# Maxima scheduled around long products, an earlier and wider first router, and a reordered last routing stage

## What was changed

In the second attention, maxima pairs come from one running list. An item with a projection or an output has one or two more of them, set before and after the long product, and named later items have one fewer. In the first router the loads are issued by the stage before; the gate's weights are padded with zeros to 32 columns, and 8 products of 512 tokens write four column tiles, which are copied and turned back by 8 transposes. In the last stage the logits come first and the transposes later, among the products of the expert limits; the fallback products that stood among the limits come behind them; three of the five products with the one-hot matrix go from VectorE to GpSimd.

```diff
         block = ctx.enter_context(nc.Block())
+        if issue:
+            @block.sync
+            def _(sp):
+                issue(sp)
 
...
     PROJECT = [(x, c) for x in ("ka", "ct", "x", "y") for c in range(2)]
-    AT = {}
+    AT, SKIP = {}, set()
     for b in range(1, B):
         for k, (x, c) in enumerate(PROJECT):
             AT[(b - 1) * NG + k // 4, (1, 3, 9, 11)[k % 4]] = (x, b, c)
+            SKIP.add(((b - 1) * NG + k // 4, (5, 7, 13, 15)[k % 4]))
     for b in range(B - 1):
+        SKIP |= {((b + 1) * NG + g, i) for g in (2, 3) for i in (5, 8)}
         AT[(b + 1) * NG + 2, 2] = ("out", b, 0)
...
 
-                if n >= NGR:
-                    return
                 if u == 0:
...
                 maxima(0, u)
+            pairs = iter(range(HALF + LEAD, NGR * NPAIR))
+
+            def next_maxima():
+                v = next(pairs, None)
+                if v is not None:
+                    maxima(v // NPAIR, v % NPAIR)
+
             for n in range(NGR):
                 for i in range(NI):
                     if i in TURNS and 2 * n + 1 + TURNS.index(i) < 2 * NGR:
                         turn(2 * n + 1 + TURNS.index(i))
-                    s, key = 2 * i + HALF + LEAD, AT.get((n, i))
+                    key = AT.get((n, i))
                     follows = (n, i - 1) in AT
                     scores(n, i, 0)
                     if follows:
-                        maxima(n + s // NPAIR, s % NPAIR)
+                        next_maxima()
                     scores(n, i, 1)
-                    if not follows:
-                        maxima(n + s // NPAIR, s % NPAIR)
+                    if not follows and (n, i) not in SKIP:
+                        next_maxima()
                     if n + i:
                         values(n if i else n - 1, (i - 1) % NI)
+                    next_maxima()
                     if key and key[0] == "out":
                         output(key, 0, NG // 2)
+                        next_maxima()
+                        output(key, NG // 2, NG)
+                        next_maxima()
                     elif key:
                         product(key)
-                    maxima(n + (s + 1) // NPAIR, (s + 1) % NPAIR)
-                    if key and key[0] == "out":
-                        output(key, NG // 2, NG)
+                        next_maxima()
                     if n == NGR - 1 and i == KT + 1:
...
 
+def route_weights(nc, ctx, S):
+
+    W = S.route = State()
+    W.Wg, W.bias, W.number = [ctx.enter_context(nc.sbuf_tensor("r0_" + x, [D, n], F32)) for x, n in (("W", 32), ("bias", X), ("number", X))]
+    W.loaded = semaphore(nc, ctx, "r0_loaded")
+    W.count = 3
+
+
+def load_route_weights(sp, S, A):
+
+    W = S.route
+    sp.dma_start(W.Wg[:, :], A["Wgate"]).then_inc(W.loaded, 16)
+    sp.dma_start(W.number[:, :], A["number"].partition_broadcast(128)).then_inc(W.loaded, 16)
+    sp.dma_start(W.bias[:, :], A["gate_b"].partition_broadcast(128)).then_inc(W.loaded, 16)
+
+
 def route(nc, S, A, src, comb):
...
         def _(pe):
-            pe.wait_ge(loaded, 16 * NLOAD)
-            for t in range(NT):
-                last = pe.matmul(ps[:, t, :], src[:, t * 128:(t + 1) * 128], Wg[:, :], start=True, stop=True)
+            pe.wait_ge(loaded, 16 * W.count)
+            for c in range(2):
+                for b in range(B):
+                    last = pe.matmul(ps_x[32 * b:32 * b + 32, c, :], Wg[:, :], src[:, batch(b, c)], start=True, stop=True)
+                last.then_inc(made_across, 1)
+            for k in range(NT // B):
+                if k % 4 == 0:
+                    pe.wait_ge(kept_across, k // 4 + 1)
+                last = pe.transpose(ps[:, k, :], across[:, k * 128:(k + 1) * 128], S.ident[:, :])
             last.then_inc(made, 1)
...
         def _(act):
+            for c in range(2):
+                act.wait_ge(made_across, c + 1)
+                act.activation(across[:, c * CH:(c + 1) * CH], ps_x[:, c, :], ACT.Identity).then_inc(kept_across, 1)
             act.wait_ge(diff, 1)
...
 
-            dve.wait_ge(loaded, 16 * NLOAD)
+            dve.wait_ge(loaded, 16 * W.count)
             dve.wait_ge(made, 1)
-            link(dve.tensor_tensor(logits[:, :, :], ps[:, :, :], every(bias[:, :]), ALU.add))
+            for b in range(B):
+                dve.tensor_tensor(logits[:, b * 8:(b + 1) * 8, :], ps[:, :, 32 * b:32 * b + X], bias[:, :].unsqueeze(1).broadcast_to([128, 8, X]), ALU.add)\
+                   .then_inc(chain, 1)
+            n = B
+            dve.wait_ge(chain, n)
             for k in range(2):
...
                     t = 4 * q + i
-                    turned = pe.transpose(ps_t[q % 2][:, i * 128:(i + 1) * 128], S.hT[:, t:N:NT], S.ident[:, :])
-                    logit = pe.matmul(ps_y[0][:, t * X:(t + 1) * X], S.hT[:, t:N:NT], Wr[:, :], start=True, stop=True)
-                turned.then_inc(rows_turned, 1)
-                return logit
+                    last = pe.transpose(ps_t[q % 2][:, i * 128:(i + 1) * 128], S.hT[:, t:N:NT], S.ident[:, :])
+                last.then_inc(rows_turned, 1)
 
...
                 pe.wait_ge(elig_ready, e + 1)
-                pe.matmul(ps_t[1][:, e:e + 1], behind, count[:, e, NT - 1:NT], start=True, stop=True).then_inc(limited, 1)
+                pe.matmul(ps_y[1][:, e:e + 1], behind, count[:, e, NT - 1:NT], start=True, stop=True).then_inc(limited, 1)
 
             def invert(q):
+                if q == 0:
+                    pe.wait_ge(rows_kept, NT // 4)
+                    pe.wait_ge(weighted, NV - 2)
                 pe.wait_ge(hot_made, q + 1)
...
             pe.wait_ge(loaded, 32)
-            for q in range(NT // 4):
-                last = row_group(q)
+            for i in range(NT):
+                last = pe.matmul(ps_y[0][:, i * X:(i + 1) * X], S.hT[:, i:N:NT], Wr[:, :], start=True, stop=True)
             last.then_inc(routed, 1)
             pe.wait_ge(fb_loaded, 32)
             up(0, 0)
             up(0, 1)
-            pe.wait_ge(rows_kept, NT // 4)
+            row_group(0)
+            row_group(1)
+            for e in range(X):
+                limit_of(e)
+                if e + 2 < NT // 4:
+                    row_group(e + 2)
             up(1, 0)
             up(1, 1)
             pe.wait_ge(chain, 1)
             fb_down(0, 0)
-            limit_of(0)
             fb_down(0, 1)
-            limit_of(1)
-            up(2, 0)
-            limit_of(2)
-            up(2, 1)
-            limit_of(3)
-            fb_down(1, 0)
-            limit_of(4)
-            fb_down(1, 1)
-            limit_of(5)
-            up(3, 0)
-            limit_of(6)
-            up(3, 1)
-            limit_of(7)
-            fb_down(2, 0)
-            fb_down(2, 1)
-            up(4, 0)
-            up(4, 1)
-            fb_down(3, 0)
-            fb_down(3, 1)
+            pe.wait_ge(based, 1)
+            for k in range(1, 4):
+                up(k + 1, 0)
+                up(k + 1, 1)
+                fb_down(k, 0)
+                fb_down(k, 1)
             for q in range(NBLK):
...
 
+            act.wait_ge(bias_made, 1)
+            bend(0)
             for q in range(NT // 4):
                 keep_rows(q)
-            act.wait_ge(bias_made, 1)
-            bend(0)
-            bend(1)
             act.wait_ge(diff, 1)
             act.activation(e2[:, :], e2[:, :], ACT.Exp).then_inc(exped, 1)
+            bend(1)
             for k in range(len(ITEMS)):
...
             pool.memset(ones[:, :], 1.0).then_inc(set_, 1)
+            pool.wait_ge(matched, 1)
+            for v in range(2, NV):
+                pool.tensor_tensor(J[:, :, v, :], hot_j[:, :, :], V[:, v, :].unsqueeze(2).broadcast_to([128, KN, ST]), ALU.mult).then_inc(weighted, 1)
             pool.wait_ge(rows_stored, 16 * (NT // 4))
...
             link(dve.tensor_tensor(V[:, 4, :], rest_all, V[:, 3, :], ALU.subtract))
-            link(dve.tensor_tensor(hot_j[:, :, :], iota_b[:, 0:ST].unsqueeze(1).broadcast_to([128, KN, ST]),
-                                   j_b[:, :].unsqueeze(2).broadcast_to([128, KN, ST]), ALU.is_equal))
-            for v in range(NV):
+            dve.tensor_tensor(hot_j[:, :, :], iota_b[:, 0:ST].unsqueeze(1).broadcast_to([128, KN, ST]),
+                              j_b[:, :].unsqueeze(2).broadcast_to([128, KN, ST]), ALU.is_equal).then_inc(matched, 1)
+            dve.wait_ge(matched, 1)
+            for v in range(2):
                 link(dve.tensor_tensor(J[:, :, v, :], hot_j[:, :, :], V[:, v, :].unsqueeze(2).broadcast_to([128, KN, ST]), ALU.mult))
...
                     comb = half.enter_context(nc.sbuf_tensor("comb0", [3 * X, N], BF16))
-                    rmsnorm(nc, S, S.hT, xn, "ln2", "rms2")
+                    route_weights(nc, half, S)
+                    rmsnorm(nc, S, S.hT, xn, "ln2", "rms2", lambda sp: load_route_weights(sp, S, A))
                     route(nc, S, A, xn, comb)
...
```

(25 more changed lines are left out.)

## The computation

```python
# first layer, experts
logits = xf @ Wgate + expert_bias
topk_p, topk_i = jax.lax.top_k(softmax(logits), 2)
topk_p = topk_p / jnp.sum(topk_p, axis=-1, keepdims=True)
...
# second layer, attention
attn = softmax(einsum('bhqd,bhkd->bhqk', query, key) / scale)
out = einsum('bhqk,bhkd->bhqd', attn, value)
y = out.transpose(0, 2, 1, 3).reshape(b, s, d_model) @ Wo_w + Wo_b
...
# second layer, experts
scores, experts = jax.lax.top_k(softmax(xf @ Wr), 2)
y_fb = gelu(xf @ fw1 + fb1) @ fw2 + fb2
for e in range(8):
    assign = experts == e
    eligible = assign.any(-1) & ~fb_mask
    rank = cumsum(eligible) - 1
    keep = eligible & (rank < CAP)
    overflow = eligible & ~keep
    fb_mask = fb_mask | overflow
    y = where(overflow, y_fb, y)
    idx = nonzero(keep, size=CAP)
    y = y.at[idx].add((gelu(xf[idx] @ W1[e] + b1[e]) @ W2[e] + b2[e]) * w_e[idx])
```

## The kernel as it stood

| | before |
|---|---|
| time, median of 3 runs | 2147.85 us |
| profiled execution | 2157.23 us |
| its span | 2155.4 us |
| TensorE busy | 1844.5 us (86%) |
| VectorE busy | 1467.7 us (68%) |
| ScalarE busy | 1111.0 us (52%) |
| GpSimd busy | 651.5 us (30%) |
| granted TensorE clock, mean | 0.934 |

### Its profile

How to read it: one execution, slowest core, us unless ns; L and a number is a source line. 1 busy time by engine, 2 the same in 40 slices (tenths; PEclk the granted TensorE clock), 3 DMA queues, 4 the chain that set the end, 5 groups by cost and what they waited for, 6 DMA issues and landing times. The chain is left out here.

```text
span 2155.4 us, 33041 instructions
## 1 busy us (share of the span) xinstructions
PE 1844.5 (86%) x12115; PEld 675.2 (31%) x12115; DVE 1467.7 (68%) x3100; ACT 1111.0 (52%) x1383; POOL 651.5 (30%) x790
## 2 busy tenths in 40 slices
PE   7455899999999999998599868888888888887888
PEld 3123333333333333332433312112211211113556
DVE  5864666667666666763244588998998899973533
ACT  4302245444445444444224258878777778774422
POOL 0032454634544455412115012303412511010052
PEclk9776699999999999999599879999999999998889
DMA  4000001000000001000121001102101111003114
GB/s 126 0 1 1 1 2 22 12 12 12 12 12 13 12 12 22 12 12 12 23 104 65 15 21 55 43 32 68 52 29 37 51 57 36 27 22 110 52 33 134
DMA packets 59333, 74.14 MB, mean 34 GB/s; under 512 B 24468, under 2 KB 40980, under 8 KB 59044
## 3 DMA queue, kind: packets, MB, share of 16 engines
q1 hardware_dynamic: 57604, 68.35, 10.8%
q0 software_dynamic: 1280, 2.62, 0.4%
q10 hardware_dynamic: 288, 1.05, 0.1%
HBM read 46.22 MB, written 16.98 MB: 29 GB/s over the span
## 5 line engine op out<-in xcount | busy, mean ns | idle before, releaser
L1568 DVE TENSOR_REDUCE h_m_half<-h_ps_max 128x1 f32<-128x512 f32 x1024 | 635.4, 682 | 62.5 <-PE h_ps_max L1282 60.0
L1454 ACT ACTIVATE h_P<-h_ps_st 128x1024 f32<-128x1024 f32 x512 | 496.9, 1022 | 89.9 <-PE h_ps_st L1298 87.0
L940 ACT ACTIVATE l_P<-l_ps_st 128x1024 f32<-128x1024 f32 (+3 forms) x384 | 306.9, 809 | 291.6 <-PE l_ps_st L819 290.6
L819 PE MATMUL l_ps_st<-l_Q,l_K 64*128 64x512 f32 (+3 forms) x1536 | 330.5, 510 | 0.1
L1018 DVE CUSTOM_DVE_ANT_0 l_masked<-l_ps_t,l_mask 128x384 bf16<-128x384 f32 (+3 forms) x512 | 230.3, 487 | 79.5 <-PE l_ps_t L777 77.9
L1282 PE MATMUL h_ps_max<-h_K,h_Q 48*128 48x512 bf16 x1024 | 204.1, 394 | 91.9 <-DVE h_m_half L1568 90.2
L1308 PE MATMUL h_ps_o<-h_P,h_V 128*9 128x512 f32 x2048 | 268.4, 596 | 0.7 <-ACT h_P L1454 0.5
L1021 DVE TENSOR_REDUCE l_m_half<-l_ps_t 128x1 f32<-128x512 f32 x256 | 164.7, 685 | 97.0 <-PE l_ps_t L777 96.9
L989 POOL TENSOR_SCALAR_AFFINE_SELECT l_P<-l_P 128x256 f32<-128x256 f32 x256 | 103.4, 409 | 384.4 <-ACT l_P L940 383.9
L1298 PE MATMUL h_ps_st<-h_Q,h_K 51*128 51x512 bf16 x1024 | 169.0, 381 | 10.2 <-ACT h_P L1454 3.5
L1282 PEld LDWEIGHTS h_ps_max<-h_K,h_Q 48*128 48x128 bf16 x1024 | 50.3, 93 | 397.3 <-DVE h_m_half L1568 374.9
(11 more groups left out here) (381 smaller groups left out, 2300.1 us busy)
## 6 DMA issues: line engine op xcount, KB each, us to landing
h_inv<-inverse_sums SPq DMA_DIRECT2D x60, 128.0 KB, 2.7
y_rows<-zero SPq DMA_DIRECT2D x8, 512.0 KB, 4.9
h_b<-h_a SPq DMA_DIRECT2D x32, 128.0 KB, 2.0
c_W<-in_W SPq DMA_DIRECT2D x16, 256.0 KB, 6.0
c_back<-y_rows SPq DMA_DIRECT2D x16, 256.0 KB, 5.3
l_packed<-l_o SPq DMA_DIRECT2D x60, 64.0 KB
l_inv<-inverse_sums SPq DMA_DIRECT2D x60, 64.0 KB
k_parts<-h_parts SPq DMA_DIRECT2D x4, 768.0 KB, 4.4
```

Of the source, the lines that this page charges most:

```text
L819: last = pe.matmul(ps_st[x % 2][:, a, 0:w], K[n // NG % 2][rows, kt * 128:(kt + 1) * 128], Q[n % NQ][rows, c, p, q0 - c * CH:q0 - c * CH + ...
L940: act.activation(P[e % PR][:, :, 0:w], ps_st[slot["s", n, i, p] % 2][:, :, 0:w], ACT.Exp, scale=0.125).then_inc(consumed, 1)
L1454: act.activation(P[e % PR][:, :, :], ps_st[x % 2][:, :, :], ACT.Exp, scale=1.0 / 12.0).then_inc(consumed, 1)
L1568: dve.tensor_reduce(m_half[:, half, 2 * p + a, qt:qt + 1], ps_max[:, t % NB, :], AX.X, ALU.max, negate=True)\
```

## Measured

Faster: a run takes 1.3% less time than it did.

The kernel with the change takes 2120.78 us (median of 4 runs, 2119.39 to 2122.08) against 2147.9 us before (median of 4 runs, 2146.82 to 2149.98): 27.1 us or 1.3% less. The ratio is 0.9867, with a 95% interval of 0.9855 to 0.9880. It is faster, and the forecast of 2126 us lay 5 us above it.

The account below looks back on a forecast made before the run. The prediction took a serial chain to bound the first router, VectorE the second attention, and a nearly full TensorE the last stage. It summed 2147.85 - 11 - 9 - 2 = 2126 us, range 2110 to 2141.

Parts of the forecast that it names:

- First router, forecast 11 us: First router, a serial chain: earlier loads and column tiles take 12 us off, less 1 us for four additions.
- The loads: First router: issuing the loads a stage earlier removes 4 us of TensorE waiting and perhaps one more ahead.
- The tiles: First router: new products at 2.1 us a half, an eviction and four transposes, some 7 us instead of 14.
- The step that carried it: First router: four column tiles run side by side, 1.05 us for four in the second attention, 0.91 us for a single product.
- The four additions in place of one: First router: four additions replace one, all on the path, costing 1 us of the saving.
- Second attention, forecast 9 us: Second attention, paced by VectorE: more maxima at projection and output items, fewer later, gain 9 us.
- a fifth of the idle time: Second attention: perhaps a fifth of VectorE's 44 us idle at its maxima is gained, 9 us.
- Last stage, forecast 2 us: Last stage: masks come about 8 us sooner, but TensorE is nearly full, so 2 us are gained.
- the price set against it: Last stage: TensorE must still do the same fallback products, 1.82 or 3.63 us a half, after a sparse loop.
- The one-hot products are shared out, so VectorE's masks come sooner.: Last stage: with routing some 3 us sooner and limits not queued, sharing brings VectorE's masks about 8 us sooner.
- The other side: Last stage and second attention: half clock for some 15 us and starved VectorE eat the gain; 2155 us, slower 0.05.

## Looking back

### Why the prediction was right, and where its terms were off

The main cause of the 27.1 us is the sum of three separate savings, each on the path that sets the end. With one part alone in the old kernel the time fell by 9.7 us (first router), 11.6 us (second attention) and 4.1 us (last stage), 25.4 us together; stage by stage the traces give 12.1, 11 and 5 to 6 us. The forecast was 22 us, of which 11, 9 and 2; by the traces all three were too small.

- **First router, forecast 11 us.** Right, and for the reason given: loads, products and VectorE stand one behind the other. The loads were put at 5 us; issued a stage earlier, with the old products kept, they shorten the trace by 3.9 us and the time by 3.4 us. The one microsecond added to the 4 us that the profile showed was not there. The tiles were put at 7 us from the first product to the logits instead of 14; it became 5.5 us. The step that carried it, that four column tiles run side by side, was read from another stage's products and held: eight products in 3.64 us, at a granted clock of 0.50, at which a single one took 1.8 us. The four additions in place of one were priced at 1 us and cost 0.2 us. So the total came near partly because a term that was too large stands against two that were too cautious.
- **Second attention, forecast 9 us.** The mechanism was right: the saving is idle time of VectorE before its maxima, 62.5 us before and 48.9 us after over the whole stage. That it lay at the long products was right too: the gaps beside projections went from 24.5 to 1.6 us. The size, a fifth of the idle time, was a guess that no row gave, and that it came close is luck. What the forecast gave no number for is which items matter. With the new order at the output products alone the time fell by 3.9 us only, so the 24 projections carry more than the 6 outputs, although a single output is longer. And part is given back: the items with one pair fewer starve VectorE in turn, by some 16 us in all.
- **Last stage, forecast 2 us.** The direction was right and the term too small; 4.1 us were measured, 5 to 6 in the traces. The forecast said that about 8 us of TensorE are idle before VectorE's last mask and kept 2 of them, as the same fallback products had to follow a sparse loop. The idle time was as it said: in the old order TensorE waited 7.8 us for the first mask, and then the 64 products that invert the dispatch went at the pace of the masks, 8.8 us for all; in the new order all masks lie ready and they take 2.9 us. The step that was mis-sized is the price set against it, 6 of the 8 us. Up to the end of these products TensorE's idle time fell from 10.4 to 3.9 us, its busy time rose by 1.6 us, and they end 65.1 us after the stage's first product instead of 70.0. The stretch behind them hardly changed (88.7 us, against 88.8 to 90.2 in four traces of the old order). There the granted clock, 1.00 ahead of the wait, was 0.50 behind it, and the next four products took 4.4 to 5.1 us instead of 3.4; but little of it reaches the end: the step that needs the gathered rows began 7.8 to 8.6 us after the inverse products in the old order and 7.7 us after them in the new, where it waits for those rows.
- **"The one-hot products are shared out, so VectorE's masks come sooner."** The masks did come 8.5 us sooner in the stage (done 60.6 us after its first product instead of 69.1), as forecast, but the sharing has no part in it. With all five products back on VectorE the masks were done after 59.2 us, and the kernel took 2144.74 us against 2144.07 us with the sharing. What is left is the earlier routing, whose first step on VectorE comes 3.5 us sooner (14.1 us after the first product instead of 17.6), and the limits that no longer queue behind fallback products; no run has these two apart.
- **The other side, that the sparse limit loop keeps the clock at half for 15 us of fallback products, and that the skipped maxima starve VectorE as long as the products did.** Both happened at a smaller scale. In the loop the granted clock is 0.72 on average; the first four products behind it took 5.34 us instead of 3.43, about 2 us more, and over the whole run of fallback products it is 0.95. In the attention 16.3 us of gaps opened, and 29.9 us closed.
- **What the profile could mislead to.** The old profile's last stage was 167.8 us and the new one's 153.8 us, but 14 us are not the change's: the old stage took 158.3 to 160.2 us in the four other traces that have it. One pause of TensorE of 5.88 us, with slower products behind it, made the rest.

### What to carry to other kernels

Where two engines hand work to each other in a fixed order and both are near full, spread the feeding work around the long products and count both sides, the gaps that close and the ones that open where work was taken away; here the 24 shorter products were worth more than the 6 longest. Where an engine waits for results that come one by one, look what it could do meanwhile that depends on nothing: here the wait of 7.8 us and the trailing behind it went, and the clock of 0.50 that TensorE was left with. When one term of a saving is cut down for a price, work the price out as well. Before a stage's length is compared across two profiles, look at the same unchanged stage in a third.

### What the runs showed of the hardware

GpSimd's products and VectorE's slowed each other as if they took turns. In the kernel after, the first of VectorE's two products with the one-hot matrix starts with GpSimd's first and takes 1.49 us; the three operations of VectorE that follow take 3.51, 3.25 and 3.35 us where they take 1.50 us (the product) and 1.21 us (one of the eight masks behind it) alone, while GpSimd's three take 3.64, 3.58 and 3.32 us; how long they take alone no run shows:

```profile
2006.83 1.49 DVE L2530 TENSOR_TENSOR c_back<-c_hot_j,c_V 128x1280 bf16<-128x1280 bf16 x1
2006.87 3.64 POOL L2444 TENSOR_TENSOR c_back<-c_hot_j,c_V 128x1280 bf16<-128x1280 bf16 x1 [42.13 <-DVE c_hot_j L2526]
2008.35 3.51 DVE L2530 TENSOR_TENSOR c_back<-c_hot_j,c_V 128x1280 bf16<-128x1280 bf16 x1
2010.48 3.58 POOL L2444 TENSOR_TENSOR c_back<-c_hot_j,c_V 128x1280 bf16<-128x1280 bf16 x1
2011.90 3.25 DVE L2533 TENSOR_TENSOR c_back<-c_iota_b,c_p_b 128x1024 bf16<-128x1024 bf16 x1
2014.02 3.32 POOL L2444 TENSOR_TENSOR c_back<-c_hot_j,c_V 128x1280 bf16<-128x1280 bf16 x1
2015.07 3.35 DVE L2533 TENSOR_TENSOR c_back<-c_iota_b,c_p_b 128x1024 bf16<-128x1024 bf16 x1
```

Three operations are each about 2 us longer, 6.2 us together, against three products of 1.5 us saved: VectorE lost the 1.6 us by which its stretch was shorter when all five products were put back on it (18.3 against 19.9 us). The Trainium skill, page "SBUF — State Buffer", section "SBUF: two separate sides", says that VectorE with two inputs in SBUF and a GpSimd operation that reads SBUF lock a shared port pair for a whole instruction, so that the other blocks and does not share; the trace agrees, with lengths that alternate as above.
